# Scattering token rows into expert slots in place of scattering token numbers

**Trace summary.** The page is one execution under the profiler, slowest core; times in us unless marked ns, Lnnn a source line. Parts: engine busy times, 40 slices in busy tenths (PEclk is TensorE's granted clock), DMA queues, the critical chain, the costliest instruction groups (busy, mean ns, idle before and its releaser), DMA issues. The chain is left out here.

```text
span 1956.2 us, 38631 instructions
## 1 busy us (share of the span) xinstructions
PE 1587.7 (81%) x10427; PEld 1295.8 (66%) x10427; DVE 1487.3 (76%) x3402; ACT 1237.0 (63%) x2362; POOL 982.4 (50%) x731
## 2 busy tenths in 40 slices
PE   5742109999999999356649999999999999699898
PEld 3421008999999999245537777777777777488777
DVE  4763217888888887465549999999999999477776
ACT  2654305666666665144449999999999999323231
POOL 2244431111111211556459899899899898123232
PEclk9775558999999999677769999999999999799999
DMA  2578847666666665477779999999899888111210
GB/s 71 169 88 74 67 56 240 225 221 223 218 219 222 223 222 153 155 238 234 219 230 270 265 262 269 267 267 262 259 273 266 264 254 243 49 33 40 57 44 22
DMA packets 295457, 363.46 MB, mean 186 GB/s; under 512 B 74037, under 2 KB 187766, under 8 KB 294902
## 3 DMA queue, kind: packets, MB, share of 16 engines
q1 hardware_dynamic: 286294, 344.18, 63.2%
q0 software_dynamic: 9120, 18.79, 3.4%
HBM read 301.80 MB, written 61.08 MB: 186 GB/s over the span
## 5 line engine op out<-in xcount | busy, mean ns | idle before, releaser
L1910 ACT ACTIVATE att_probs<-att_negated,att_neg_max 128x512 f32<-128x512 f32 x512 | 373.1, 729 | 27.0 <-DVE att_neg_max L1957 26.9
L1966 DVE TENSOR_TENSOR att_pT_lo<-att_pT_bank,att_pT_hi 128x512 fp32r<-128x512 f32 x512 | 351.3, 686 | 0.4 <-ACT att_pT_hi L1918 0.3
L1864 PE MATMUL att_pT_bank<-kept_ident,att_probs 128*128 128x128 f32 x2048 | 308.0, 273 | 0.0
L1918 ACT CAST att_pT_hi<-att_pT_bank 128x512 fp32r<-128x512 f32 x512 | 295.7, 578 | 6.1 <-PE att_pT_bank L1864 0.2
L1185 POOL DMA_INDIRECT moe_x<-scratch_h_rows,moe_ids x78 | 91.4, 1171 | 403.0 <-DMA moe_ids<-scratch_slot_token 216.4
L1864 PEld LDWEIGHTS att_pT_bank<-kept_ident,att_probs 128*128 128x128 f32 x2048 | 256.4, 141 | 43.7 <-issue 0.7
L1855 PE MATMUL att_score_bank<-att_qk 128*128 128x512 f32 x512 | 241.6, 473 | 27.1 <-DMA att_qk<-scratch_qk_rows 24.4
L1263 ACT ACTIVATE moe_hid<-moe_up_bank,moe_b 128x256 f32<-128x256 f32 x312 | 131.1, 473 | 171.3 <-PE moe_up_bank L1221 166.7
L1876 PE MATMUL att_mix_bank<-att_pT_hi,att_v 128*33 128x512 f32 x512 | 222.2, 434 | 1.1 <-ACT att_mixed L1924 1.1
L1876 PE MATMUL att_mix_bank<-att_pT_lo,att_v 128*33 128x512 f32 x512 | 202.0, 395 | 0.0
L1235 PE MATMUL moe_down_bank<-moe_w_hi,moe_hid_hi 128*128 128x256 f32 x624 | 181.2, 290 | 23.6 <-DVE moe_hid_lo L1300 23.5
(11 more groups left out here) (351 smaller groups left out, 4236.5 us busy)
## 6 DMA issues: line engine op xcount, KB each, us to landing
moe_w<-in_L_cond_exp_w_dram SPq DMA_DIRECT2D x78, 1024.0 KB, 7.4
attention_ahead_bias<-in_fside_Bx16xSxS_dram SPq DMA_DIRECT2D x64, 1024.0 KB, 6.2
att_bias<-in_fside_Bx16xSxS_dram SPq DMA_DIRECT2D x64, 1024.0 KB, 6.1
att_qk<-scratch_qk_rows SPq DMA_DIRECT2D x384, 64.0 KB, 5.4
scratch_e_rows<-moe_out SPq DMA_DIRECT2D x39, 256.0 KB, 2.3
scratch_v_rows<-qkv_v_parts SPq DMA_DIRECT2D x8, 1056.0 KB, 9.2
att_v<-scratch_v_rows SPq DMA_DIRECT2D x128, 66.0 KB, 4.9
scratch_qk_rows<-qkv_qk_hi SPq DMA_DIRECT2D x32, 256.0 KB
```

Source lines behind the costliest of these rows:

```text
L1864: last = eng.transpose(pT_bank[s % 4][:, c * P:(c + 1) * P], probs[s % 4][:, c * P:(c + 1) * P], k["ident"][:])
L1910: eng.activation(probs[s % 4][:], negated[s % 4][:], ACT.Exp, bias=neg_max[s % 4][:], scale=-1.0).then_inc(probs_ready, 1)
L1918: eng.copy(pT_hi[j][:, :, t * P:(t + 1) * P], pT_bank[s % 4][:].rearrange("p (c q) -> p c q", q=P)).then_inc(pT_high, 1)
L1966: eng.tensor_tensor(pT_lo[j % 2][:, :, cols], pT_bank[s % 4][:].rearrange("p (c q) -> p c q", q=P), pT_hi[j][:, :, cols].bitcast(F32), ALU ...
```

**Timings so far.**

| what | before |
|---|---|
| time, median of 3 runs | 1941.22 us |
| profiled execution: time / span | 1958.0 us / 1956.2 us |
| TensorE busy | 1587.7 us (81%) |
| VectorE busy | 1487.3 us (76%) |
| ScalarE busy | 1237.0 us (63%) |
| GpSimd busy | 982.4 us (50%) |
| TensorE busy from 100 to 250 us (route) | 22.86, 11.61 and 8.94 us in the three stretches of 50 us |
| TensorE busy from 500 to 700 us (experts) | 95.16 and 95.47 us in the two stretches of 100 us |
| rows h to their store, to landing | 21.8 us for 512 KB |
| first token numbers of the experts loaded | issued at 285.3 us |

**Computes.**

```python
h_flat = h.reshape(-1, D)                                  # 4096 x 256
probs = jax.nn.softmax(h_flat @ router_w, axis=-1)         # 8 experts
gates, idx = jax.lax.top_k(probs, 2)
gates = gates / gates.sum(-1, keepdims=True)
combine = zeros((N, E)).at[arange(N)[:, None], idx].add(gates)
hid = relu(einsum('nd,edf->nef', h_flat, exp_w1) + exp_b1)  # 256 -> 1024
eout = einsum('nef,efd->ned', hid, exp_w2) + exp_b2         # 1024 -> 256
y = einsum('ned,ne->nd', eout, combine)
x = x + y.reshape(x.shape)
```

**Patch.** Slots hold rows now: the table of token numbers and the store of h in token order are gone, and each scatter writes 128 rows of 1 KB into `x_slots`. All rows h stay in SBUF and each pair has its own slots, so GpSimd waits for the scatters once, at the end; its loop over the pairs is written out. SyncE writes zeros: 7 spare tiles early, and at the end 256 rows behind each expert's last row, at an address read from the counts. The expert stage loads a tile's rows with one plain transfer on SyncE's queue.

```diff
-REGION = TOK
+REGION = TOK + SLOTS
 N_ROWS = (NE + 1) * REGION
+SPARE = TILES - NE * TOK * 2 // NE // SLOTS
...
-                    eng.wait_ge(zeroed, 1)
-                    eng.dma_start(k["slot_token"].rearrange("(p n) o -> p (n o)", p=P), zeros_i[:]).then_inc(stored, 16)
...
-        h_rows = [m.sb(f"h_rows{h}", [P, TT, D]) for h in two]
+        h_rows = m.sb("h_rows", [P, B, TT, D])
...
-                    for h in two:
-                        eng.wait_ge(rows_sb, 2 * i + h + 1)
-                        eng.sem_inc(passed_sp, 1)
-                        eng.dma_start(k["h_rows"][ds((2 * i + h) * S, S), :].rearrange("(t p) d -> p t d", p=P), h_rows[h][:]
-                                      ).then_inc(rows_stored[h], 16)
-                        if next:
+                    if next:
+                        for h in two:
                             store_y0(i + 1, h)
...
+                eng.wait_ge(zeroed, 1)
+                eng.dma_start(k["x_slots"][NE * REGION:NE * REGION + SPARE * SLOTS].rearrange("(o p j) d -> p o (j d)", p=P, o=SPARE),
+                              zeros[:].unsqueeze(1).to_broadcast([P, SPARE, SLOTS // P * D])).then_inc(tails_stored, 16)
...
+                eng.wait_ge(counts_known, 1)
+                for e in range(NE):
+                    row = eng.value_load(tail_row[0:1, e:e + 1], min_val=e * REGION, max_val=e * REGION + TOK)
+                    eng.dma_start(k["x_slots"][ds(row, SLOTS), :].rearrange("(p j) d -> p (j d)", p=P), zeros[:]
+                                  ).then_inc(tails_stored, 16)
...
-                def scatter(i, tiles, final=False, last_two=False):
-
-                    slots, numbers = (last_slot_i, last_token) if final else (slot_i, token)
+                def scatter(i, tiles):
+
                     if tiles.start == 0:
                         eng.wait_ge(slots_ready, i + 1)
+                        eng.wait_ge(rows_sb, 2 * i + 2)
                         eng.sem_inc(passed_pool, 1)
                     for t in tiles:
                         for j in two:
-                            eng.indirect_dma_start(k["slot_token"], bass.IndirectOffsetOnAxis(slots[:, t, j:j + 1], 0),
-                                                   numbers[:, t:t + 1], None).then_inc(scattered, 16)
-                    if tiles.stop == T2 and not last_two:
-
-                        eng.wait_ge(scattered, 16 * 2 * T2 * (i + 1))
-                        eng.sem_inc(slots_free, 1)
+                            eng.indirect_dma_start(k["x_slots"], bass.IndirectOffsetOnAxis(slot_i[:, i, t, j:j + 1], 0),
+                                                   h_rows[:, 2 * i + t // TT, t % TT, :], None).then_inc(scattered, 16)
...
-                    if not final:
-                        eng.wait_ge(slots_free, i + 1)
...
-                def load_ids(n, h):
-                    eng.dma_start(ids[h][:], k["slot_token"][ds(first_row(n), SLOTS), :].rearrange("(p j) o -> p (j o)", j=SJ)
-                                  ).then_inc(ids_loaded[h], 16)
+                def load_x(n, h):
+                    eng.dma_start(x[h][:], k["x_slots"][ds(first_row(n), SLOTS), :].rearrange("(p j) d -> p j d", j=SJ)
+                                  ).then_inc(x_loaded[h], 16)
...
-                load_ids(0, 0)
+                load_x(0, 0)
                 load_w1(0, 0)
-                load_ids(1, 1)
                 load_bias(0, 0)
-                eng.wait_ge(x_gathered[0], 16 * SJ)
                 load_w2(0, 0)
+                load_x(1, 1)
                 load_w1(1, 1)
...
-                        eng.wait_ge(x_gathered[h], 16 * SJ * (i + 1))
+                        eng.wait_ge(xT_ps, n + 1)
+                        eng.sem_inc(passed_sp, 1)
                         eng.wait_ge(w1_split, Q * (n + 1))
                         eng.sem_inc(passed_sp, 1)
-                        load_ids(n + 2, h)
+                        load_x(n + 2, h)
                         load_w1(n + 2, h)
...
-                def gather(i, h):
-                    eng.wait_ge(ids_loaded[h], 16 * (i + 1))
-                    eng.sem_inc(passed, 1)
-                    for j in range(SJ):
-                        eng.indirect_dma_start(x[h][:, j, :], None, k["h_rows"],
-                                               bass.IndirectOffsetOnAxis(ids[h][:, j:j + 1], 0)).then_inc(x_gathered[h], 16)
...
-                    eng.wait_ge(x_gathered[h], 16 * SJ * (i + 1))
+                    eng.wait_ge(x_loaded[h], 16 * (i + 1))
```

More of the change, by code:

```diff
@@ L151, in stage_setup @@
         iota_i = m.sb("iota_i", [P, 2 * TT, NE], I32)
-        zeros_i = m.sb("zeros_i", [P, N_ROWS // P], I32)
         ids_bank, weight_bank, b1_bank, style_bank = (m.ps(f"{name}_bank") for name in ("ids", "weight", "b1", "style"))
@@ L158, in stage_setup @@
         stored = m.sem("stored")
-        constants, zeroed = m.sem("constants"), m.sem("zeroed")
+        constants = m.sem("constants")
         pool, dve = m.sem("pool"), m.sem("dve")
@@ L229, in _ @@
                         eng.dma_start(dst, src).then_inc(later_loaded, 16)
-                eng.wait_ge(stored, 32)
+                eng.wait_ge(stored, 16)
                 eng.wait_ge(later_loaded, 16 * len(later_loads))
@@ L241, in _ @@
                                   base=0, pattern=[[-1, P]], channel_multiplier=1).then_inc(constants, 1)
-                eng.memset(zeros_i[:], 0).then_inc(zeroed, 1)
                 eng.wait_ge(rows_ready, 1)
@@ L457, in stage_route @@
         x_in, x_loaded = k["x_in"], k["x_loaded"]
+        zeros, tail_row = m.sb("zeros", [P, SLOTS // P * D]), m.sb("tail_row", [1, NE], I32)
         xT = [m.sb(f"xT{h}", [P, DC, S]) for h in two]
@@ L488, in stage_route @@
         row_i = m.sb("row_i", [P, PAIRS, 2 * T2], I32)
-        slot_i, last_slot_i = m.sb("slot_i", [P, T2, 2], I32), m.sb("last_slot_i", [P, T2, 2], I32)
-        token, last_token = m.sb("token", [P, T2], I32), m.sb("last_token", [P, T2], I32)
+        slot_i = m.sb("slot_i", [P, PAIRS, T2, 2], I32)
         mask_raw = m.sb("mask_raw", [P, T2, S], U8)
@@ L515, in stage_route @@
         rank_ps, rank_read = m.sem("rank_ps"), m.sem("rank_read")
-        slots_ready, slots_kept, slots_free = m.sem("slots_ready"), m.sem("slots_kept"), m.sem("slots_free")
+        slots_ready, slots_kept = m.sem("slots_ready"), m.sem("slots_kept")
         rows_known = m.sem("rows_known")
-        y0_stored, rows_stored = ([m.sem(f"{name}_stored{h}") for h in two] for name in ("y0", "rows"))
+        zeroed, counts_known, tails_stored = m.sem("zeroed"), m.sem("counts_known"), m.sem("tails_stored")
+        y0_stored = [m.sem(f"y0_stored{h}") for h in two]
         gaps_stored, slots_stored = m.sem("gaps_stored"), m.sem("slots_stored")
@@ L599, in _ @@
                     eng.wait_ge(y0_stored[h], 16 * (PAIRS + 1))
-                    eng.wait_ge(rows_stored[h], 16 * (PAIRS + 1))
                 eng.wait_ge(gaps_stored, 16 * (PAIRS + 1))
@@ L603, in _ @@
                 eng.wait_ge(slots_stored, 16)
+                eng.wait_ge(tails_stored, 16 * (NE + 1))
             @block.tensor
@@ L766, in rows_out @@
                 def rows_out(i, h):
-                    eng.wait_ge(rows_stored[h], 16 * (i + 1))
                     eng.wait_ge(rows_ps, 2 * i + h + 1)
                     for j in two:
-                        last = eng.copy(h_rows[h][:, 2 * j:2 * j + 2, :].rearrange("p t d -> p (t d)"), turn_bank[h][j][:])
+                        last = eng.copy(h_rows[:, ds(2 * i + h, 1), 2 * j:2 * j + 2, :].rearrange("p o t d -> p (o t d)"),
+                                        turn_bank[h][j][:])
                     last.then_inc(rows_sb, 1)
@@ L808, in _ @@
                 for h in two:
-                    eng.sem_inc(rows_stored[h], 16)
                     eng.sem_inc(y0_stored[h], 16)
@@ L867, in body @@
                         if before:
-                            scatter(i - 1, range(scattered_by[n], scattered_by[n + 1]), last_two=not next)
+                            scatter(i - 1, range(scattered_by[n], scattered_by[n + 1]))
                         if next and n < 2:
@@ L875, in _ @@
                         root(step, level, h, h)
[L876 to L883, removed]
+                for i in range(PAIRS):
+                    body(step, i, i < PAIRS - 1, before=(i > 0))
+                scatter(PAIRS - 1, range(0, T2))
                 eng.wait_ge(scattered, 16 * 2 * T2 * PAIRS)
@@ L954, in choose, with assign @@
                     eng.tensor_tensor(chosen[:, 0:T2, :], pick[0][:], pick[1][:], ALU.add).then_inc(chosen_ready, 1)
-                def assign(step, i, final=False):
+                def assign(step, i):
                     eng.wait_ge(gaps_stored, 16 * (i + 1))
-                    if not final:
-                        eng.wait_ge(slots_free, i + 1)
                     eng.tensor_tensor(gap[:], top[:, 1, :], top[:, 0, :], ALU.subtract)
```

(15 more changed lines are left out.)

**Outcome.** New time over old: 0.9712, so faster.

The changed kernel takes 1887.31 us (median of 4 runs, 1885.97 to 1887.79) against 1943.01 us before (median of 4): ratio 0.9712, 95% interval 0.9676 to 0.9747, faster by 55.7 us.

The account below looks back on a forecast made before the run. The prediction took GpSimd with its scatters to bound the route stage and TensorE the expert stage. Waits removed, less the roots' chain, plus the plain load, 59 - 20 + 5 = 44 us, gave 1941 to 1897 us, range 1870 to 1922.

Parts of the forecast that it names:

- The stage and the wait: Route stage, GpSimd the limit: separate buffers for rows and slots take away its two scatter waits, 33.75 and 25.22 us, 59 us.
- What the roots' own chain gives back: Route stage: roots then wait for their own pair's norms through ScalarE, TensorE and VectorE, 10 us a pair, 20 us lost.
- The drain behind the last scatter: End of route stage: row scatters drain about as fast as issued, zeros and tile table cost little; no gain counted.
- The plain load for the first tile, 5 us: Experts' start: one plain load replaces the numbers' load and the gather, saving about 5 us.
- The expert stage at its pace: Expert stage, TensorE the limit: first matmuls waited 1.5 us over 39 tiles, so no gain except ahead of the first tile.
- The way to the other side: Route stage: row scatters one behind another at 3.7 us each end at 345 us; about 2015 us; 0.07 for slower.
- The sum: Whole kernel: 59 - 20 + 5 = 44 us saved, from 1941 to about 1897 us.

**Why the prediction was right in direction and range, and where its steps missed.**

**The main cause.** The kernel before scattered 4-byte token numbers into slots that lie side by side, and such writes land slowly and hold up the other transfers. With the order within that packed table changed, so that neighbouring slots are 576 bytes apart, and nothing else but what this order needs, the kernel took 1887.55 us, 0.9631 (0.9593 to 0.9669) of the kernel before run beside it, and a plain store of 512 KB of h landed in 3.5 us against 21.8 us; the changed kernel took 1887.31 us. Scattering rows of 1 KB does the same, since each row has its own kilobyte. What in the memory or the DMA engines makes neighbours slow is not shown.

**The stage and the wait: right in place, wrong in cause.** The prediction put the limit of the route stage at GpSimd's two waits of 33.75 and 25.22 us for its scatters and said that separate buffers take them away. They are gone. But with the separate buffers alone, numbers still scattered side by side, the kernel took 1938.41 us against 1947.53 us beside it (ratio 0.9966, 0.9938 to 0.9995); and with rows scattered and the waits put back it took 1887.2 us, each wait 1.6 us. The wait was where slow writes showed, not what cost the time. This step failed: the waits were taken as what the change removes, and the change removes the slow landing.

**What the roots' own chain gives back: mis-sized.** After a pair's scatters GpSimd computes inverse roots of norms that the next pairs need. The prediction allowed 10 us a pair, 20 us, for waits for these norms that the long waits had hidden. The changed kernel waits 3.8 us after the first pair (2.26 us for norms, 1.55 us for the next slots) and nothing after the second. From first to last scatter the traces show 154.3 and 98.3 us, 56.0 us saved where 39 were forecast. The 10 us were an estimate with no row behind it. The waits are small where the transfers are quick: with the separate buffers alone, and slow transfers, first to last scatter took 135.1 us in the traced execution, so that between the traces some 40 of the 59 us came back as other waits.

**The drain behind the last scatter: left out.** The prediction expected row scatters to land about as fast as they are issued, which they do (2.5 us), but gave the end of the stage no gain. From the start of the last scatter to the next stage's first load it took 22.8 us before and 8.8 us after, 13.9 us less; the two times before, 262.53 and 285.3 us, were there to be read. The stage ends when all scatters have landed: the last landing that the trace records is at 278.6 us before and 209.8 us after, 16.1 and 2.4 us behind the last issue, and the first load follows 6.7 and 6.4 us later. The slow store of 32 KB, issued at 245.88 us, was down at 274.2 us, so it did not end the stage. Meanwhile hardly anything ran but GpSimd's last three scatters, as this stretch of before shows (us; busy us of TensorE, its weight loads, VectorE, ScalarE and GpSimd; granted clock, share of the DMA engines, GB/s):

```profile
260.00:280.00 20.00, 0.00 (x0) 0.00 (x0) 0.00 (x0) 0.00 (x0) 2.87 (x3) 0.50 0.15 0
```

The last DMA packet starts at 266.2 us, 12.4 us ahead of the last landing. So what is slow here is not a queue of packets still to be taken up, as far as the profile records them.

**The plain load for the first tile, 5 us: missed.** The prediction said that one plain load in place of a load of numbers and a gather brings the first tile's rows 5 us sooner. From the issue of the numbers' load at 285.3 us to the landing of the first gather at 291.5 us those two took 6.2 us, and a plain load takes 2.7 us, so the rows could come 3.5 us sooner at most; and they were not what the first tile waited for. From the stage's first load to the first matmul of the experts it was 10.0 us and is 10.8 us. Before, ScalarE waited for the first weights and then only 0.33 us for the rows:

```profile
291.32 2.18 ACT L1248 CAST moe_w_hi<-moe_w 128x512 fp32r<-128x512 f32 x4 [50.91 <-DMA moe_w<-in_L_cond_exp_w_dram]
293.83 0.59 ACT L1252 CAST moe_xT_hi<-moe_xT_bank 128x512 fp32r<-128x512 f32 x1 [0.33 <-PE moe_xT_bank L1207]
```

The rows now land early, as TensorE's timeline of the changed kernel shows (the transposes of the rows, then the first matmul):

```profile
218.88 1.12 PE L1179 MATMUL moe_xT_bank<-kept_ident,moe_x 128*128 128x128 f32 x4 [39.99 <-DMA moe_x<-scratch_x_slots]
226.97 0.58 PE L1193 MATMUL moe_up_bank<-moe_xT_hi,moe_w_hi 128*128 128x256 f32 x1 [6.97 <-DVE moe_xT_lo L1253]
```

and ScalarE's names what the first matmul waits for, the first weights and their conversion, which stand ahead of the rows' conversion in its program:

```profile
223.09 2.18 ACT L1220 CAST moe_w_hi<-moe_w 128x512 fp32r<-128x512 f32 x4 [37.91 <-DMA moe_w<-in_L_cond_exp_w_dram]
225.17 0.58 ACT L1224 CAST moe_xT_hi<-moe_xT_bank 128x512 fp32r<-128x512 f32 x1
```

The second weights no longer stand behind the gather, so the first tile's output comes 3.1 us sooner after the first load (25.7 against 28.8 us), but the other 38 tiles take 3.4 us longer (473.7 against 470.3 us).

**The expert stage at its pace: right in sum.** Nothing was expected there beyond the first tile, and from first load to last output it is 499.1 and 499.4 us; the 3.1 us gained and the 3.4 us lost cancel, which was not foreseen.

**The way to the other side.** Row scatters landing one behind another at 3.7 us each did not come about: all 64 were issued within 98.3 us and landed 2.5 us after their issue (median).

**The sum.** 44 us were forecast and 55.7 us measured between the medians. But the 59 us of waits were read in an execution of 1958.0 us and taken off a median of 1941 us; between the two traces the gain is 70.2 us, and that is what the 44 us have to be held against. The 20 us given back were too many, the 13.9 us of drain were missing, and the 5 us of the plain load were not there. That 1887.31 us lies in the range of 1870 to 1922 us is in part luck: a cause that the prediction did not name gave the gain.

**What to carry to other kernels.**

When an engine waits long for small scattered writes, look at how soon the plain transfers beside them land before buying more buffers: if those are slow as well, the writes may be the cause, and the waits then move elsewhere, as they did here. Do not scatter single words into slots that lie side by side without trying another spacing; 64 bytes between them, or an order that keeps neighbours apart, was as good here as rows of 1 KB, and the gathers could stay. A wait that looks long may be free once what it waits for is quick; try it before restructuring around it.

**What the runs showed of the hardware that was not expected.**

Scattered 4-byte writes are not slow by their size here, but by where they fall: the runs with 4 bytes at 64 and at 512 bytes' distance took 1885.54 and 1890.13 us, that with whole entries of 512 bytes 1889.41 us, where the kernels with slots side by side took 1930.45 to 1970.76 us in single executions. The Trainium skill ("DMA: Bandwidth & Descriptors", Specifications) gives 512 bytes as the least transfer for full rate and says that smaller ones are read, modified and written. No full rate was asked for here, one scatter of 128 writes each 1.26 us; under that load writing 512 bytes of an entry in place of 4 gained nothing that could be measured, and distance gained the whole.

With neighbours written side by side the time differed between two chips: the kernel before took 1934.9 to 1955.89 us on one and 1958.96 to 1970.76 us on the other, where the kernels with spaced numbers took 1884.71 to 1895.57 us on the first and 1881.78 to 1893.72 us on the second. Why is open.

The end of a slow scatter lies behind its packets: in the kernel before the last packet of the route stage starts at 266.2 us and the last scatter is recorded as landed at 278.6 us, with no packet at work in the last 10 us of it.

The plain load of a tile's rows did not quicken the expert stage's pace. From the first tile's output to the last tile's, 38 tiles, the two traces with it show 473.7 and 473.2 us, the six with gathers 464.6 to 470.4 us. From 320 to 680 us the matmuls into `moe_up_bank` take 283 ns in mean in the changed kernel and 278 ns in the kernel before; why is open.
